# The logits' conditioning moves from VectorE to matmuls with the identity

## The diff under test

Each block's PSUM sums get two further f32 matmuls, the 128 x 128 identity times vT repeated over the 512 columns. ScalarE copies the finished sums to SBUF; VectorE keeps the reduction. The load of the next input block is released after the products (x_used) in place of after the sums. On VectorE the weights' dequantisation stands directly behind the clip, where two blocks of logits stood between them.

```diff
--- before.py
+++ after.py
@@ -145,6 +145,7 @@
         w_int = s.sem("w_int")
         u_mm, u_done, v_mm, v_done = s.sem("u_mm"), s.sem("u_done"), s.sem("v_mm"), s.sem("v_done")
         L_mm, L_read, dq, w_deq = s.sem("L_mm"), s.sem("L_read"), s.sem("dq"), s.sem("w_deq")
+        x_used = s.sem("x_used")
         w_tr, w_hi, w_lo = s.sem("w_tr"), s.sem("w_hi"), s.sem("w_lo")
         mx_own, mx_all, sc_own, sc_done = s.sem("mx_own"), s.sem("mx_all"), s.sem("sc_own"), s.sem("sc_done")
 
@@ -172,7 +173,7 @@
                 xT = a["xT"].rearrange("(k p) n -> p k n", p=P)
                 for j in range(NB):
                     if j >= XBUFS:
-                        sp.wait_ge(L_mm, j - XBUFS + 1)
+                        sp.wait_ge(x_used, j - XBUFS + 1)
                     sp.dma_start(xin[j % XBUFS][:], xT[:, :, j * BLK:(j + 1) * BLK]).then_inc(d_x[j % XBUFS], 16)
 
             @block.scalar
@@ -191,9 +192,14 @@
                 act.wait_ge(v_mm, 1)
                 act.activation(vT[:], ps_set[:, K * BATCH:2 * K * BATCH], ACT.Copy).then_inc(v_done, 1)
 
-                for g in range(NG):
-                    act.wait_ge(w_tr, g + 1)
-                    act.activation(wTh[:, g * BLK:(g + 1) * BLK], ps_w[g % 2][:], ACT.Copy).then_inc(w_hi, 1)
+                for j in range(NB):
+                    act.wait_ge(L_mm, j + 1)
+                    for m in range(K):
+                        ins = act.activation(L[:, m, j * BLK:(j + 1) * BLK], ps_L[j % 2][m][:], ACT.Copy)
+                    ins.then_inc(L_read, 1)
+                    for g in GROUPS_AFTER.get(j, ()):
+                        act.wait_ge(w_tr, g + 1)
+                        act.activation(wTh[:, g * BLK:(g + 1) * BLK], ps_w[g % 2][:], ACT.Copy).then_inc(w_hi, 1)
 
             @block.tensor
             def _(pe):
@@ -204,7 +210,15 @@
                     for m in range(K):
                         for k in range(K):
                             i = pe.matmul(ps_L[j % 2][m][:], wcond[:, K + k, m * P:(m + 1) * P], xin[j % XBUFS][:, k],
-                                          start=(k == 0), stop=(k == K - 1))
+                                          start=(k == 0), stop=False, skip_group_check=True)
+                    i.then_inc(x_used, 1)
+
+                def conditioning(j):
+                    pe.wait_ge(v_done, 1)
+                    for m in range(K):
+                        out = ps_L[j % 2][m][:].rearrange("p (t b) -> p t b", b=BATCH)
+                        v = vT[:, m].unsqueeze(1).to_broadcast([P, BLK // BATCH, BATCH])
+                        i = pe.matmul(out, cst[:, C_ID:C_ID + P], v, start=False, stop=True, skip_group_check=True)
                     i.then_inc(L_mm, 1)
 
                 pe.wait_ge(d_small, 96)
@@ -221,8 +235,10 @@
                         i = pe.matmul(ps_set[:, c0:c0 + BATCH], wcond[:, k, m * P:(m + 1) * P], uT[:, k],
                                       start=(k == 0), stop=(k == K - 1))
                 i.then_inc(v_mm, 1)
-                for j in range(1, NB):
-                    logits(j)
+                for j in range(NB):
+                    if j > 0:
+                        logits(j)
+                    conditioning(j)
                     for g in GROUPS_AFTER.get(j, ()):
                         if g == 0:
                             pe.wait_ge(w_deq, 1)
@@ -252,12 +268,6 @@
                 def logits(j):
 
                     cols = slice(j * BLK, (j + 1) * BLK)
-                    dve.wait_ge(L_mm, j + 1)
-                    for m in range(K):
-                        out = L[:, m, cols].rearrange("p (t b) -> p t b", b=BATCH)
-                        o = dve.tensor_tensor(out, ps_L[j % 2][m][:].rearrange("p (t b) -> p t b", b=BATCH),
-                                              vT[:, m].unsqueeze(1).to_broadcast([P, BLK // BATCH, BATCH]), ALU.add)
-                    o.then_inc(L_read, 1)
                     dve.wait_ge(L_read, j + 1)
                     dve.tensor_reduce(blkmax[:, j:j + 1], L[:, :, cols], mybir.AxisListType.XY, ALU.max,
                                       apply_absolute_value=True).then_inc(sc_own, 1)
@@ -274,12 +284,9 @@
                 c.step(dve.tensor_scalar(wscale[:, 3], wscale[:, 1], SC, None, ALU.mult))
                 c.step(dve.tensor_tensor(w3, w3, wscale[:, 2].unsqueeze(2).to_broadcast(wide), ALU.mult))
                 dve.tensor_scalar(wint[:], wraw, 7.0, -8.0, ALU.min, ALU.max).then_inc(w_int, 1)
-                dve.wait_ge(v_done, 1)
-                logits(0)
-                logits(1)
                 dve.wait_ge(w_int, 1)
                 dve.tensor_tensor(w3, i3, wscale[:, 3].unsqueeze(2).to_broadcast(wide), ALU.mult).then_inc(w_deq, 1)
-                for j in range(2, NB):
+                for j in range(NB):
                     logits(j)
                     for g in GROUPS_AFTER.get(j, ()):
                         low(g)
```

## The computation

```python
def _L0_cond_ref(encoded_utterance, element_embeddings, weight_matrix, W_proj, b_proj):
    u = jax.nn.gelu(encoded_utterance @ W_proj + b_proj, approximate=False)
    W_u, W_e = weight_matrix[:D], weight_matrix[D:]
    return (u @ W_u)[:, None, :] + jnp.einsum('bnd,dc->bnc', element_embeddings, W_e)

# reference(): x is 16 x 256 x 256, cond is 16 x 256
x = x + _L0_ffn_ref(_L0_cond_ref(cond, x, ...), w_gate, w_up, w_down)   # quantised feed-forward
x = x + _L1_ffn_ref(_L1_cond_ref(cond, x, ...), ...)                    # a GRU, then a mixture of 8 experts
```

## The kernel as it stood

| | before |
|---|---|
| median of 3 | 1343.1 us |
| profiled execution | 1340.84 us, span 1339.0 us |
| mean granted TensorE clock | 0.953 |
| PE busy | 1236.2 us (92%) |
| DVE busy | 999.9 us (75%) |
| ACT busy | 643.8 us (48%) |

### One profiled run, no edit

How to read it: one execution, slowest core, us unless ns; L and a number is a source line. 1 busy time by engine, 2 the same in 40 slices (tenths; PEclk the granted TensorE clock), 3 DMA queues, 4 the chain that set the end, 5 groups by cost and what they waited for, 6 DMA issues and landing times. The chain is left out here.

```text
span 1339.0 us, 46220 instructions
## 1 busy us (share of the span) xinstructions
PE 1236.2 (92%) x19397; PEld 935.7 (70%) x19397; DVE 999.9 (75%) x4198; ACT 643.8 (48%) x1940; POOL 207.1 (15%) x169
## 2 busy tenths in 40 slices
PE   5799997869999999999999999948999999999996
PEld 2344443348888888989888898844776866866865
DVE  7656899968888888888888888865567466566562
ACT  0256995834555455554545453323444444444442
POOL 0000000000000000000000000015545445355323
PEclk9899998969999999999999999758999999999998
DMA  6000000021000000000000000249657487375412
GB/s 219 9 1 1 0 1 0 29 86 47 24 24 28 28 24 27 24 27 27 24 27 27 24 27 15 78 119 187 118 101 147 85 128 150 56 155 133 71 23 33
DMA packets 102865, 78.89 MB, mean 59 GB/s; under 512 B 53888, under 2 KB 95232, under 8 KB 102400
## 3 DMA queue, kind: packets, MB, share of 16 engines
q1 hardware_dynamic: 85456, 52.26, 14.3%
q0 software_dynamic: 15360, 21.31, 11.1%
q10 hardware_dynamic: 1840, 2.36, 0.5%
HBM read 44.97 MB, written 20.45 MB: 49 GB/s over the span
## 5 line engine op out<-in xcount | busy, mean ns | idle before, releaser
L1352 PE MATMUL ex_ps_f<-all_shared,all_ewh_fc 128*128 128x512 f16 (+1 forms) x768 | 198.1, 345 | 13.6 <-DMA all_shared<-ex_got 13.6
L365 PE MATMUL gu_ps_p<-all_x0h,all_shared 128*128 128x512 f16 x576 | 174.5, 385 | 19.4 <-ACT ffn_qup L437 11.9
L1310 POOL DMA_INDIRECT ex_got<-state_rows,all_gidx x80 | 80.1, 1001 | 643.0 <-POOLq L1142 618.9
L1365 PE MATMUL ex_ps_y<-all_ewh_pj,ex_Gh 128*128 128x256 f16 x640 | 174.5, 273 | 0.0
L1365 PE MATMUL ex_ps_y<-all_ewl_pj,ex_Gh 128*128 128x256 f16 x640 | 174.5, 273 | 0.0
L1365 PE MATMUL ex_ps_y<-all_ewh_pj,ex_Gl 128*128 128x256 f16 x640 | 174.5, 273 | 0.0
L1392 ACT ACTIVATE ex_gel<-ex_ps_f,all_fcb 128x512 f32<-128x512 f32 (+1 forms) x192 | 118.0, 615 | 97.3 <-PE ex_ps_f L1352 97.3
L1321 POOL DMA_INDIRECT out_dram<-ex_y,all_sidx x80 | 125.1, 1563 | 203.6 <-ACT ex_y L1403 201.5
L847 PE MATMUL gru_ps_d<-gru_qh,all_shared 128*128 128x128 f16 x672 | 148.5, 221 | 0.0
L1352 PE MATMUL ex_ps_f<-all_shared,all_ewl_fc 128*128 128x512 f16 (+1 forms) x384 | 132.6, 345 | 0.0
L1352 PEld LDWEIGHTS ex_ps_f<-all_shared,all_ewh_fc 128*128 128x128 f16 x768 | 75.4, 98 | 77.2 <-DMA all_shared<-ex_got 13.9
(11 more groups left out here) (217 smaller groups left out, 3920.8 us busy)
## 6 DMA issues: line engine op xcount, KB each, us to landing
all_wst_fc<-in_c_fc_dram SPq DMA_DIRECT2D x8, 1024.0 KB, 6.2
all_wst_pj<-in_c_proj_dram SPq DMA_DIRECT2D x8, 1024.0 KB, 10.3
state_rows<-gru_rows SPq DMA_DIRECT2D x33, 128.0 KB, 1.7
lg_xin<-in_xT_dram SPq DMA_DIRECT2D x8, 512.0 KB, 6.9
gru_xin<-in_xT_dram SPq DMA_DIRECT2D x28, 128.0 KB, 2.2
out_dram<-gru_xrows SPq DMA_DIRECT2D x28, 128.0 KB, 1.7
all_shared<-in_iota_dram SPq DMA_DIRECT2D x1, 2048.0 KB, 7.3
out_dram<-all_cst SPq DMA_DIRECT2D x20, 64.0 KB, 1.9
```

Of the source, the lines that this page charges most:

```text
L365: ins = pe.matmul(ps[bank], w, x, start=(n == 0), stop=(n == 3 * K - 1))
L1310: pool.indirect_dma_start(out=got[p][:, t], out_offset=None, in_=table, in_offset=bass.IndirectOffsetOnAxis(ap=gidx[:, n:n + 1], axis=0))\
L1352: ins = pe.matmul(ps_f[u % RFC][:, 0:nt * P], w, x, start=(n == 0), stop=(n == 3 * K - 1))
L1365: ins = pe.matmul(ps_y[t % 2][:, 0:D], x[gb][:, k, cs], w[p][1][:, k], start=(n == 0), stop=(n == 3 * HM - 1))
```

## A guess before measuring

TensorE was taken to bound the late logits stage: 20.7 + 10.9 + about 17 + 14.5 us put the last sums near 63 us, the maxima 11.8 us later, shifting later stages; predicted 1355 us, range 1350 to 1358.

## Measured

The edit cost 0.86% of the run time.

| | before | after |
|---|---|---|
| median of 6 | 1342.93 us | 1353.66 us |
| lowest, highest | 1340.66, 1343.6 us | 1351.95, 1355.1 us |
| ratio, 95% interval | | 1.0086 (1.0076 to 1.0096) |
| profiled execution | 1340.84 us, span 1339.0 us | 1354.13 us, span 1352.3 us |

The changed kernel is slower by 10.7 us. The spans of the two profiles differ by 13.3 us, but each is a single execution, and the executions of one kernel lie up to 3.2 us apart. So the place of the loss is read from the stage: the gate stage's first matmul starts at 58.65 us before and at 69.80 us after, 11.15 us later.

The account below looks back on a forecast made before the run.

Parts of the forecast that it names:

- the engine that has no gap: Logits stage: TensorE's own products and transposes fill the last full period of 4.31 us, so added matmuls lengthen it.
- The price of an added matmul: Logits stage on TensorE: 0.91 us per f32 matmul of 512 columns, 1.8 us a block, some 14.5 us over eight blocks.
- The relief for TensorE: Logits stage: TensorE's waits of about 2.1 us go.
- The reason given for the relief: VectorE loses sixteen additions of 0.68 us and dequantisation ends about 5 us earlier, ending TensorE's wait for it.
- The first conditioning's wait: Start of the logits stage: TensorE's first conditioning waits 0.4 us for the copied vector.
- The end of the stage: Behind the last sums: ScalarE's two copies of about 0.6 us and the 1.22 us reduction cost the same as before.
- The sum of the prediction: Logits stage: last sums near 63 us instead of 51.4, maxima near 66.3 us, 11.8 us later, shifting every later stage.
- the four blocks with transposes: Late logits stage on TensorE: about 17 us, at 4.31 us each, the last a little less.
- the identity matmuls are hidden or nearly free: Rival, logits stage: TensorE's 2.1 us of waits go, kernel about 1341 us; no separate chance given.
- as little per column as the f32 transposes: Rival, logits stage: identity matmuls priced per column like f32 transposes, kernel about 1349 us; no separate chance given.

## Afterwards

### Why the prediction came out right, and which of its terms were off

The forecast was 1355 us, slower by 12 us, because two f32 matmuls per block come onto the engine that has no gap. The kernel took 1353.66 us, slower by 10.7 us (ratio 1.0086, 1.0076 to 1.0096). The cause was the one forecast. But the price of a matmul and the relief were mis-sized, the reason given for the relief did not hold, and that the sum came so near is in part because it did not use the waits that the text names.

**The main cause** is the sixteen f32 identity matmuls on TensorE. With them left out and all else of the change kept, the kernel took 1341.0 us, 3.6 us less than the kernel before on the same chip (1344.57 us). With them alone added to the kernel before, VectorE's additions kept, it took 1355.02 us, ratio 1.0081 to the kernel before, against the whole change's 1.0086. In the traces they lengthen TensorE's stretch, from its first regular work to the last transposes, from 27.62 to 41.37 us, 13.75 us.

**The price of an added matmul** was put at 0.91 us, 14.5 us in all; it is 0.86 us, 13.75 us in all. The step that failed was taking a merged row of 24 matmul records, 10.91 us for three blocks, as pure work. The same row without the identity matmuls, and with the PSUM banks freed early by ScalarE, is 10.55 us, so 0.36 us of the 10.91 were a short wait inside the row. It can be placed. From the starts of the single records TensorE could have begun the products of block 2 at 23.82 us; VectorE's additions, the row at 22.69 us below, freed the first pair of PSUM banks at 23.97 us, and the products began at 24.12 us. Of the rest, 0.17 us is the tail of the last matmul, which a duration counts and a start-to-start time doesn't.

**The relief for TensorE** was put at 2.1 us, the sum of the idle times listed in these rows of the kernel before. Below them stand the last transposes, which end the stretch, and the row of VectorE.

```profile
32.59 1.09 PE L233 MATMUL lg_ps_ps_w<-all_cst,ffn_R 128*128 128x128 f32 x8 [1.37 <-DVE ffn_R L281]
33.88 3.67 PE L206 MATMUL lg_ps_ps_L<-lg_xin,lg_wcond 128*128 128x512 f32 x8 [0.20 <-DVE ffn_R L258]
38.09 1.25 PE L233 MATMUL lg_ps_ps_w<-all_cst,ffn_R 128*128 128x128 f32 x8 [0.54 <-DVE all_shared L249]
...
51.24 0.60 PE L233 MATMUL lg_ps_ps_w<-all_cst,ffn_R 128*128 128x128 f32 x4
```

```profile
22.69 1.28 DVE L258 TENSOR_TENSOR ffn_R<-lg_ps_ps_L,lg_vT 128x512 f32<-128x512 f32 x2
```

The waits came to 3.3 us: the stretch of the kernel before took 30.93 us, and that of the change without its identity matmuls, in which TensorE never waits, 27.62 us. The listed idle times are 1.2 us short of it. About 0.7 us of this are waits inside busy rows: 10.91 against 10.55 us, 1.09 against 1.04, 3.67 against 3.60 and 1.25 against 1.04. The other 0.5 us are three tails of 0.17 us, as the idle time in a row is counted only from the modelled end of the last matmul.

**The reason given for the relief** was that VectorE is lightened and the dequantisation ends earlier. In the changed kernel neither matters to TensorE. With the identity matmuls added and both left as before, the stretch is 41.37 us, just that of the changed kernel, and with the dequantisation alone put back behind two blocks it is 41.38 us, with no wait ahead of the transposes (the dequantisation ended at 36.79 us, the transposes started at 39.68 us). TensorE itself comes so much later that there is nothing left to wait for. Only without the identity matmuls do the copies on ScalarE and the earlier dequantisation show a gain; what each of them contributes to it was not tried separately.

**The first conditioning's wait** for the copied vector was forecast at 0.4 us. TensorE could have gone on at about 20.78 us (in the kernel before the products followed the start of the small matmuls by 0.81 us, and here these start at 19.97 us) and went on at 21.22 us, 0.44 us.

**The end of the stage** behind the last sums was forecast to cost the same as before. From the start of the last transposes to the reduction over all blocks it took 3.26 us before and 3.05 us after, so it fell by 0.2 us.

**The sum, from the traces:** 13.75 - 3.31 + 0.44 - 0.21 = 10.7 us, and 0.47 us more for a first block of products that ran slower in the profile of after (5.54 against 5.07 us, explained in the last section). The reduction over all blocks is 11.14 us later.

**The sum of the prediction** was 11.8 us, though the terms that it names give 14.5 - 2.1 + 0.4 = 12.8 us. It added up the blocks at the pace of the last, undisturbed period (4.31 us) instead, which leaves 51.4 - 20.3 - 10.9 - 17 = 3.2 us for the waits that go. That this lies near the measured 3.3 us does not come from the waits it named. Of its 1.1 us too much, 0.75 us are the price of the added matmuls, 0.36 us the wait left inside the row of three blocks and 0.2 us the end of the stage; the four blocks with transposes, put at 17 us, took 17.24 us (32.02 to 49.26 us without the identity matmuls), which takes 0.24 us off again.

**The rivals.** That the identity matmuls are hidden or nearly free did not happen. Nor did they cost as little per column as the f32 transposes, of which eight with 128 columns each take 0.87 us from start to start: a pair of matmuls with 512 columns would then have cost 0.87 us, and it cost 1.72 us. With vector and identity in f16 the pair fell from 1.72 to 0.43 us and the kernel took the time of the kernel before (1344.5 us, ratio 1.0, 0.999 to 1.0009). So the price is not that of the repeated operand or of the hand-over, but of f32. The Trainium skill, "FP8 and Floating Point Precision", section "TensorE Precision Notes", says that a true f32 matmul takes four passes through the array; the trace agrees, 0.86 against 0.215 us per matmul of 512 columns. The Trainium skill, "TensorE: Matmul & The Clock Gate", section "Wait — 56ns, not 53.3ns?", gives 215.7 ns from start to start for 512 columns at 2.4 GHz; the f16 pair here (0.43 us, granted clock 1.00) agrees.

### What to carry to other kernels

Before work is moved, ask whether the engine that gets it has time to spare. VectorE's additions cost 0.68 us each, but TensorE was the engine that filled the period, and two f32 matmuls of 0.86 us each per block outweighed all that VectorE and the waits gave back; with the additions still in place the loss was the same. Before an elementwise addition is turned into an accumulating matmul, price the matmul in the precision of its operands (here 1.72 us a pair in f32, 0.43 us in f16), take the price from start to start in a row without waits, and compare it with the waits that the addition causes. The idle times listed in the profile showed only 2.1 of 3.3 us of waits here. A run of the stage without the added work, compared row by row from start to start, showed all of them.

### What the runs showed of the hardware that was not expected

The first block of f32 products is slow by an amount that changes from run to run: 5.07, 5.54, 6.05, 6.37, 6.39 and 6.66 us in six profiles, against 3.60 us for every later block whose row has no wait in it. TensorE had done nothing before 12.7 to 12.9 us, and then 1.9 us of small matmuls with 16 columns. In the changed kernel's groups by form its matmuls between 16 and 18 us, then between 23 and 26.4 us read:

```profile
L212 PE MATMUL lg_ps_ps_L<-lg_xin,lg_wcond 128*128 128x512 f32 x3 | 2.8, 1061 | 0.0
```

```profile
L212 PE MATMUL lg_ps_ps_L<-lg_xin,lg_wcond 128*128 128x512 f32 x8 | 3.6, 592 | 0.0
```

The slow records take 1061 ns and start 0.85 us apart, the others take 592 ns and start 0.43 us apart, so the slow ones go at half the pace, while the granted clock reads 1.00 in both stretches. The 1.00 is no measurement that early. The trace's first record of the clock comes only inside the first block, at 17.41 us before and 18.35 us after, and says full speed; what lies ahead of it is counted as full speed because nothing is on record. Up to that record the matmuls are slow in each of the six traces, and from it on they are fast. If TensorE ran at 1.2 GHz, half its clock, up to that record, each first block should take longer by half the time from its start to the record:

| kernel | half the time from the block's start to the first clock record | how much longer than 3.60 us the block took |
|---|---|---|
| before | 1.41 us | 1.47 us |
| after | 1.88 us | 1.94 us |
| without the identity matmuls | 2.72 us | 2.77 us |
| before, identity matmuls added | 2.73 us | 2.79 us |
| identity matmuls in f16 | 2.39 us | 2.45 us |
| dequantisation put back | 3.01 us | 3.06 us |

The two columns agree within 0.06 us. Later in the kernel the clock is on record at the lower level, and there the pace is the same half: the gate stage of after begins behind an idle time of 6.61 us, its granted clock from 69.80 to 71 us is 0.50, and its first two f16 matmuls of 512 columns take 0.83 us from start to start, against 0.43 us at 1.00. The Trainium skill, "TensorE: Matmul & The Clock Gate", section "What's actually happening", says that an idle array starts at 1.2 GHz and that the number of slow matmuls changes from run to run; the six first blocks agree with both. Up to 1.6 us of difference between two profiles of this stage comes from it, more than the terms that the prediction missed by, and it has to be taken out before two stages are compared.
